# Layer 2 over the cells: VectorE takes the remainder before the comparison, and the remainder and the one-hot two units behind it

## What was changed

One line: the order of VectorE's stages in a slot, and how many units behind each one runs.

```diff
-                over(dve, [(0, pick), (1, left), (1, mark), (3, result)], PER, UNITS, 1)
+                over(dve, [(4, result), (2, left), (0, pick), (2, mark)], PER, UNITS, 1)
```

## The computation

```python
src, dst = edges[0], edges[1]
edge_feat = jnp.concatenate([vertices[src], vertices[dst]], axis=-1)
edge_feat = jnp.maximum(edge_feat @ ew1 + eb1, 0.0) @ ew2 + eb2
aggregated = jnp.zeros_like(vertices).at[dst].add(edge_feat)
combined = jnp.concatenate([vertices, aggregated], axis=-1)
return jnp.maximum(combined @ vw1 + vb1, 0.0) @ vw2 + vb2
```

## The kernel as it stood

| what | number |
|---|---|
| median of 3 runs (lowest, highest) | 8430.17 us (8426.71, 8432.96) |
| profiled execution: time, span | 8439.92 us, 8438.2 us |
| the pass of layer 2, first `pick` to last `result` | 5134.15 to about 6103 us |
| VectorE busy, 5300 to 5400 us | 95.78% |
| TensorE matmul busy, same stretch | 72.60%, granted clock 0.97 |
| ScalarE, GpSimd busy, same stretch | 40.02%, 36.21% |
| DMA engines' share, same stretch | 0.48 |
| TensorE in a unit: `gather` 42 matmuls, `seg` 7 | 1.40 us, 0.74 us |
| VectorE's wait for `hi` before `left`, whole pass | 25.9 us, nearly all at the turns of the loop |
| index DMA, median from issue to landing | 4.3 us |

### Its profile

One profiled execution on the slowest core, in us unless ns is written; L12 is line 12 of the kernel. 1 busy time (PEld: TensorE's weight loads), 2 busy tenths in 40 slices (PEclk: granted clock), 3 DMA queues, 4 the chain that ended last, 5 costly groups with the idle time before them and its releaser, 6 DMA issues. The chain is left out here.

```text
span 8438.2 us, 174484 instructions
## 1 busy us (share of the span) xinstructions
PE 5875.3 (70%) x43699; PEld 4994.5 (59%) x43699; DVE 5358.2 (64%) x12025; ACT 2604.6 (31%) x6191; POOL 5217.7 (62%) x5420
## 2 busy tenths in 40 slices
PE   5888888888655555555466666777787777777773
PEld 4777777777444444444344445666656666666661
DVE  4333333333555555555599968999947777777775
ACT  1111111111233333333355543443323333333330
POOL 3777777777477777777644422333327777777770
PEclk9999999999655555555555558999955555555555
DMA  3444444444222222222232313444423333233320
GB/s 95 125 121 124 121 125 121 125 121 124 53 67 67 67 67 67 67 67 67 66 108 104 110 57 124 167 163 163 147 65 82 83 83 82 82 82 83 82 73 8
DMA packets 633198, 802.45 MB, mean 95 GB/s; under 512 B 295416, under 2 KB 444270, under 8 KB 626678
## 3 DMA queue, kind: packets, MB, share of 16 engines
q1 hardware_dynamic: 431704, 458.26, 18.2%
q0 software_dynamic: 150432, 258.62, 10.9%
q10 hardware_dynamic: 50830, 82.24, 3.1%
HBM read 646.08 MB, written 153.20 MB: 95 GB/s over the span
## 5 line engine op out<-in xcount | busy, mean ns | idle before, releaser
L1135 POOL DMA_INDIRECT work<-p_tab,idx x3136 | 2972.8, 948 | 1226.4 <-issue 952.0
L1171 PE MATMUL bank<-rows,stack_all 64*128 64x128 f32 x6272 | 1622.7, 437 | 731.8 <-DVE stack_all L1304 731.2
L1171 PEld LDWEIGHTS bank<-rows,stack_all 64*128 64x128 f32 x6272 | 1393.8, 324 | 899.0 <-DVE stack_all L1304 601.7
L1586 POOL DMA_INDIRECT cells<-msg_all,idx_e x1564 | 1500.2, 959 | 547.7 <-issue 474.3
L1323 DVE TENSOR_TENSOR work<-work,bank 128x512 f32<-128x512 f32 x784 | 539.3, 688 | 1429.7 <-DMA work<-p_tab,idx 1419.6
L1601 PE MATMUL bank<-rows,stack_all 32*128 32x64 f32 x3136 | 767.1, 422 | 904.6 <-ACT stack_all L1624 904.6
L1601 PEld LDWEIGHTS bank<-rows,stack_all 32*128 32x128 f32 x3136 | 696.2, 323 | 986.0 <-ACT stack_all L1624 734.9
L1185 PE MATMUL bank<-onehot,msg_all 128*128 128x32 f32 (+1 forms) x6272 | 1176.3, 351 | 13.2 <-DVE onehot L1387 9.2
L1185 PEld LDWEIGHTS bank<-onehot,msg_all 128*128 128x128 f32 (+1 forms) x6272 | 1071.6, 277 | 188.6 <-issue 178.6
L1236 ACT ACTIVATE msg_all<-work 128x512 f32<-128x512 f32 x392 | 246.9, 630 | 1753.4 <-DVE work L1323 1749.1
L1945 POOL TENSOR_TENSOR msg_all<-work,msg_all 128x448 bf16<-128x448 f32 x343 | 354.8, 1034 | 667.3 <-ACT msg_all L1921 667.3
(11 more groups left out here) (221 smaller groups left out, 8741.5 us busy)
## 6 DMA issues: line engine op xcount, KB each, us to landing
work<-idx_t SPq DMA_DIRECT2D x343, 448.0 KB, 4.3
cells<-fill_row ACTq DMA_DIRECT2D x98, 796.2 KB
parts<-cells SPq DMA_DIRECT2D x49, 1592.5 KB, 6.6
stack_all<-dst_f SPq DMA_DIRECT2D x1176, 64.0 KB
work<-p_tab,idx POOLq DMA_INDIRECT x3136
stack_all<-in_feat_cols SPq DMA_DIRECT2D x784, 64.0 KB
work<-in_edge SPq DMA_DIRECT2D x392, 128.0 KB
cells<-msg_all,idx_e POOLq DMA_INDIRECT x1564
```

Source lines behind the costliest of these rows:

```text
L1135: pool.indirect_dma_start(z[q][:, j * hid:(j + 1) * hid], None, p_tab[layer], bass.IndirectOffsetOnAxis(ap=idx[q][:, j:j + 1], axis=0))\
L1171: mm = nc.tensor.matmul(bank[q % 2][:, j * hid:(j + 1) * hid], stack[q][0:depth, j * P:(j + 1) * P], rows[q][0:depth, 0:hid], start=True, ...
L1586: pool.indirect_dma_start(cells, bass.IndirectOffsetOnAxis(ap=idx_e[q][0:n, j:j + 1], axis=0), row_buf[q][0:n, j * ROW:(j + 1) * ROW], Non ...
```

## On the chip

The edit saved 2.3% of the run time.

The changed kernel takes 8240.49 us (8203.81 to 8243.72, six runs) against 8432.06 us before (six runs): a ratio of 0.9768, 95% interval 0.9754 to 0.9783, so it is faster by 191.6 us. The profiled execution has a span of 8238.3 us.

A forecast was written before the change was run, and what follows sets the result against it. VectorE was taken to bound layer 2's pass; a unit falling from 2.74 to about 2.18 us gains 0.56 us by 343 units, 192 us, giving 8240 us, between 8195 and 8315 us (faster 0.92).

The forecast's parts named there:

- The price: Layer 2's pass, VectorE's `pick`: about 0.6 us of its 1.29 us is being shut out while GpSimd subtracts; 0.69 us otherwise.
- the forecast's sum: Layer 2's pass: a gain of 0.56 us a unit by 343 units, 192 us.
- That the collision is an exclusion: Layer 2's pass: `pick` begins 0.23 us after GpSimd's `lo`, is shut out, and ends 0.48 us after `lo` ends.
- That the one-hot may take the place over the subtraction: Layer 2's `mark` over `lo` is not shut out; a unit counts 1.00 us for it.
- The forecast's way to a slower kernel: Layer 2's `mark` shut out for 1.03 us over `lo`: unit about 3.2 us, time about 8585 us; slower 0.04.
- That the distance pays nothing itself but is needed: Layer 2's pass: with `left` two units behind, `hi` has more time; no size given.
- The unit: Layer 2's VectorE cycle: `left` 0.53, `pick` 0.62, `mark` 1.00 and a seventh of the `result`, about 2.18 us.
- the smaller gain that the forecast allowed for: Layer 2's pass: TensorE or the index loads become the bound, near 2.4 us a unit; no separate chance given.
- The turns of the loop: Layer 2's loop turns: about 4 us each, staying much the same, as TensorE's late start causes them.

## Afterwards

### Why the prediction was right

The main cause: in the old order VectorE's comparison (`pick`) began 0.23 us into GpSimd's subtraction (`lo`) and stood still until that was over, so it took 1.29 us; in the new order it runs in the gap between the remainder (`left`) and the subtraction and takes 0.68 us. Shown by cutting the subtraction to one column of 64 with the old order kept: the comparison fell from 1286 to 681 ns, and the pass of layer 2 from 969.1 to 799.7 us.

- *The price.* The forecast put 0.6 us of each comparison down to GpSimd, from one comparison that ran at the start of the pass while GpSimd was idle. The medians are 1286 ns before and 683 ns after: 0.603 us by 343 units is 207 us as an upper figure, since a comparison that follows a `result` was only 1.02 us before. By the means, 1246 and 685 ns, it is 192 us; the pass became 193.5 us shorter and the kernel 191.6 us faster, 8240.49 us where 8240 was forecast. The size of the gain follows from the forecast's sum; that it came out within a microsecond is luck, as the rest of the program alone varied by 34 us between the profiled executions of this case.
- *That the collision is an exclusion.* The forecast read the comparison as shut out while GpSimd subtracts. With a `result` ahead of it the comparison started 0.27 us later and was 0.27 us shorter: its end hangs on the end of the subtraction and not on its own start. In the kernel before, 341 of 343 comparisons lay over a subtraction, and all of these ended 0.48 us after it. The Trainium skill, "SBUF — State Buffer", section "SBUF: two separate sides", says that VectorE and GpSimd share a pair of ports as an exclusive lock: a VectorE instruction in a two-port mode, or one with two inputs from SBUF against a GpSimd instruction that reads SBUF, blocks fully while GpSimd has it. This trace agrees that it blocks, with the 0.48 us; that the comparison, with one input tensor in SBUF, runs in a two-port mode no row shows.
- *That the one-hot may take the place over the subtraction.* The forecast took this from layer 1, where a one-hot of the same shape lay 0.57 us over GpSimd's subtraction at an unchanged 1.07 us. Now it lies 0.90 us over it and takes 1.09 us in the median (1.07 before); with the subtraction cut down it takes 1.10 us all the same. One of its two inputs is in PSUM; by the same rule of the Trainium skill ("SBUF — State Buffer", "SBUF: two separate sides") only two inputs from SBUF, or a two-port mode, would meet GpSimd; the 1.09 and 1.10 us agree. The forecast's way to a slower kernel, a shut-out one-hot and 8585 us, didn't happen.
- *That the distance pays nothing itself but is needed.* The forecast said only that `hi` gets more time. It is more than a comfort: with the new order and the old distance the kernel took 8649.01 us, slower than before, as VectorE in most units waited 1.07 us for the gather of the comparison just ahead. With the new distance and the old order it took 8423.23 us, not to be told from before (ratio 0.9975 to 1.0002). From the end of a gather to its remainder there are now 1.57 us (5403.13 to 5404.70), before 1.20 us (5603.06 to 5604.26).
- *The unit.* Forecast 2.18 us, measured 2.12 us from comparison to comparison, with 0.27 us for a `result` in every seventh: 2.16 us. The forecast charged the `result` to the new unit alone and took the old 2.74 us from a unit without one. It did not say why, but that was right: in the old order a `result` only took 0.27 us from the time that the comparison behind it was shut out, so it cost nothing. TensorE stayed under the unit (89.7% busy), and so did the index loads, so the smaller gain that the forecast allowed for, near 2.4 us a unit, didn't come: their median landing stayed at 4.3 us while the rate in the pass rose from 163 to 205 GB/s.
- *The turns of the loop.* Forecast about 4 us each and unchanged. VectorE's waits for `hi` over the whole pass were 27.9 us after and 28.0 us before (the 25.9 us in the table of before leave out the first unit's 2.1 us). After, 1.9 us of that is the first unit and the rest six turns, at 3.6 to 4.9 us each; before, six turns took 3.6 to 4.7 us each. One of after shows TensorE late by itself:

```profile
5412.66 2.63 PE L1962 MATMUL bank<-parts,work 128*128 128x64 bf16 x42 [4.70 <-issue]
...
5415.40 0.54 ACT L1927 ACTIVATE msg_all<-bank 128x448 bf16<-128x448 f32 x1 [5.20 <-PE bank L1962]
5415.97 0.62 DVE L1893 SCALAR_TENSOR_TENSOR work<-bank,msg_all 128x448 f32<-128x448 f32 x1 [4.80 <-ACT msg_all L1927]
```

TensorE stands 4.70 us without a wait that the profile shows and then takes 2.63 us for 42 matmuls that take 1.40 us elsewhere. The second part is the clock: the granted clock was 1.00 up to 5412.6, then 0.53 from 5412.6 to 5415.3 (the lower of its two levels, 1.2 GHz, for nearly all of it), and 1.00 again from 5416.4; before it fell, TensorE had stood idle. What the 4.70 us are, no run took apart. The second unit of distance does not hide them: VectorE still waited 4.80 us at this turn.

### What to carry to other kernels

When a VectorE instruction takes much longer in the steady loop than the same one does elsewhere in the trace, look at what GpSimd does at that moment: if the ends of the two keep a fixed gap whatever the start, the one is shut out by the other. Here an order that put an instruction with a PSUM operand over GpSimd's instead cost nothing. Such a change of order can also need a longer distance between a producer and its consumer: here the order alone lost 2.6%, the distance alone gave nothing, and both gave 2.3%.

### What was not expected of the hardware

The gap that the comparison fits into is narrow, 0.09 us between its end and the subtraction's start, and yet it held for all 343 units: the smallest gap is 0.09 us, and the longest comparison took 704 ns. The order holds itself, since the subtraction can start only through ScalarE after the remainder, and the comparison follows the remainder on VectorE at once.

With the subtraction gone from the old order as well, the two orders still differ by 21.6 us of the pass (799.7 and 778.1 us). The old order at this shorter unit waited 50 times for `hi` (45.0 us) and the new one 7 times (29.7 us); the rest of that difference was not taken apart.

Layer 1's pass has the same collision, and the change leaves it there. VectorE's subtraction (L1763), with both inputs in SBUF, lies over GpSimd's in 342 of 343 units of the kernel before and ends 0.48 us after it each time:

```profile
4300.31 1.03 POOL L1814 TENSOR_TENSOR work<-work 128x448 bf16<-128x448 f32 x1 [1.17 <-ACT work L1790]
4300.54 1.28 DVE L1763 TENSOR_TENSOR work<-parts,work 128x448 f32<-128x448 f32 x1
```

The one that meets no subtraction takes 0.62 us; the median of all is 1.28 us. What another order would be worth there was not tried.
